# Second batch centred by a TensorE product in banks of its own, and first-batch routing ahead of its norm, in a fused AdaLN transformer kernel

### Which function is being tuned?

```python
o = o @ out_w.T + out_b                     # windowed attention, output product
x = x + ga * (2 * roll(o))                  # gated, added to the stream
h = _layernorm(x, axis=-1) * (1 + cb) + sb  # layer norm, modulated per batch: this is z
# _L1_ffn_ref(h), run LOOPS = 2 times on z:
zn = _rmsnorm(z, norm_w)
combine = _combine_weights(zn, w_macro, w_micro)  # softmaxes, top 2 of 4 groups, top 1 of 2 experts
hdn = silu(einsum('td,efd->tef', zn, w1))         # 8 experts, F = 256
y = einsum('tef,edf->ted', hdn, w2)
z = z + einsum('td,te->td', y, combine)
```

### What was edited?

The output product, mean (now centring) and norm products of the second batch get banks of their own (`quad[3]` for chunk 2, `quad[2]` for chunk 3; the variances still go to `bank[0]` and `bank[1]`). `out_product(2)`, with its bias and addition, moves in front of the first batch's rms norm, and `out_product(3)` waits no longer for that norm's Ln. For chunks 2 and 3 `mean` and `centre_chunk` are replaced by one product with `centre_w` (identity less 1/128), whose result stays in PSUM, read there by the square and by `modulate`. On TensorE four fp16 products that nothing reads (`keep_busy(4)`) stand after `logits` and four more after `first_product(0)`; `turn_weights` goes ahead of `var(4, 2)` and `var(4, 3)`, and `first_product(1)` goes behind them. On ScalarE `exp_logits` goes ahead of the squares and `move_weights` ahead of the last `inv_root` pair. On VectorE steps 0 to 2 of `route` go ahead of `modulate(2)` and `modulate(3)`; steps 3 and 4 stay behind them.

```diff
-        out_bank = [bank[0][:], bank[1][:]]
+        out_bank = [bank[0][:], bank[1][:], quad[3], quad[2]]
+        var_bank = [bank[0][:], bank[1][:]]
...
             def out_product(c):
                 pe.wait_ge(W["o_ready"], 4 * (c + 1))
-                if c >= 2:
-                    pe.wait_ge(W["att_ready"], c - 1)
-                    pe.wait_ge(N["ln"], norm_count(4, "ln", c - 1))
-                mm(out_bank[c % 2], owT[:], oT[:, c * CH:(c + 1) * CH], start=True, stop=True)\
+                if c == 2:
+                    pe.wait_ge(W["v_ready"], NT)
+                if c == 3:
+                    pe.wait_ge(W["pT_ready"], NT)
+                mm(out_bank[c], owT[:], oT[:, c * CH:(c + 1) * CH], start=True, stop=True)\
                     .then_inc(W["att_product"], 1)
...
+            def centre(c):
+                pe.wait_ge(W["x_att"], 6)
+                mm(out_bank[c], centre_w[:], xT[:, c * CH:(c + 1) * CH], start=True, stop=True)\
+                    .then_inc(N["centred"], 1)
+
+            def keep_busy(n):
+                for i in range(n):
+                    mm(bankY[:], w1h[:, 0, 0:P], w1h[:, 0, P:P + CH], start=True, stop=True)
...
+                    need(pe, N["ln"], norm_count(k, "ln", c + 1) - 2)
+                    to = var_bank[c % 2]
...
                 if j == TAIL_AT + 6:
+                    out_product(2)
                     var(4, 0)
                     var(4, 1)
...                                            # TensorE, after the loop
-            out_product(2)
+            pe.wait_ge(W["w_lo"], 4)
             out_product(3)
             logits(0, 0)
-            mean(2)
-            mean(3)
-            pe.wait_ge(W["w_lo"], 4)
+            keep_busy(4)
+            centre(2)
+            centre(3)
             first_product(0)
+            keep_busy(4)
             var(3, 2)
             var(3, 3)
-            first_product(1)
+            turn_weights(0, 0)
+            turn_weights(0, 1)
             var(4, 2)
             var(4, 3)
-            turn_weights(0, 0)
-            turn_weights(0, 1)
+            first_product(1)
             first_product(2)
...                                            # ScalarE
+                of = out_bank[c] if k == 3 and c >= 2 else (xc if k == 3 else z)[:, cs]
+                A(sq[:, cs], of, ACT.Square).then_inc(N["squared"], 1)
...
                 if j == TAIL_AT + 7:
+                    att_biased(2)
                     inv_root(4, 0)
                     inv_root(4, 1)
-            att_biased(2)
             att_biased(3)
             xn_high(0, 0)
             xn_high(0, 1)
+            exp_logits(0, 0)
             square(3, 2)
             square(3, 3)
-            exp_logits(0, 0)
             inv_root(3, 2)
             inv_root(3, 3)
             square(4, 2)
             square(4, 3)
+            move_weights(0, 0)
+            move_weights(0, 1)
             inv_root(4, 2)
             inv_root(4, 3)
-            move_weights(0, 0)
-            move_weights(0, 1)
...                                            # VectorE
-                V.scalar_tensor_tensor(out=xc[:, cs], in0=xc[:, cs], scalar=mod[:, 1, 4, b:b + 1],
+                V.scalar_tensor_tensor(out=xc[:, cs], in0=xc[:, cs] if c < 2 else out_bank[c], scalar=mod[:, 1, 4, b:b + 1],
...
                 if j == TAIL_AT + 7:
+                    add_attention(2)
                     rms(0, 0)
                     rms(0, 1)
-            add_attention(2)
             add_attention(3)
+            route(0, 0, 0)
             xn_low(0, 0)
             xn_low(0, 1)
-            centre_chunk(2)
-            centre_chunk(3)
-            route(0, 0, 0)
             route(0, 0, 1)
+            route(0, 0, 2)
             modulate(2)
             modulate(3)
-            route(0, 0, 2)
             route(0, 0, 3)
             route(0, 0, 4)
```

More of the change, by code:

```diff
@@ L912, in mean @@
                 pe.wait_ge(W["x_att"], (3, 3, 6, 6)[c])
-                mm(out_bank[c % 2], mean_w[:], xT[:, c * CH:(c + 1) * CH], start=True, stop=True).then_inc(N["mean"], 1)
+                mm(out_bank[c], mean_w[:], xT[:, c * CH:(c + 1) * CH], start=True, stop=True).then_inc(N["mean"], 1)
+            def centre(c):
[5 more added lines that the diff above has]
+                    mm(bankY[:], w1h[:, 0, 0:P], w1h[:, 0, P:P + CH], start=True, stop=True)
             def var(k, c):
@@ L917, in var @@
                 if k < 5:
-                    to = out_bank[c % 2]
+                    need(pe, N["ln"], norm_count(k, "ln", c + 1) - 2)
+                    to = var_bank[c % 2]
                 elif c % 2 == 0:
@@ L1232, in att_biased @@
                     act.wait_ge(W["x_att"], (0, 1, 3, 4)[c - 1])
-                A(ffn[:, c % 2, :], out_bank[c % 2], ACT.Identity, bias=ob_v[:]).then_inc(W["att_ready"], 1)
+                A(ffn[:, c % 2, :], out_bank[c], ACT.Identity, bias=ob_v[:]).then_inc(W["att_ready"], 1)
             def square(k, c):
@@ L1243, in square @@
                 cs = slice(c * CH, (c + 1) * CH)
-                A(sq[:, cs], (xc if k == 3 else z)[:, cs], ACT.Square).then_inc(N["squared"], 1)
+                of = out_bank[c] if k == 3 and c >= 2 else (xc if k == 3 else z)[:, cs]
+                A(sq[:, cs], of, ACT.Square).then_inc(N["squared"], 1)
             def inv_root(k, c):
                 cs = slice(c * CH, (c + 1) * CH)
-                bank_v = out_bank[c % 2] if k < 5 else (bankM, bank[1])[c % 2][:]
+                bank_v = var_bank[c % 2] if k < 5 else (bankM, bank[1])[c % 2][:]
                 act.wait_ge(N["var"], norm_count(k, "var", c + 1))
@@ L1647, in centre_chunk @@
                 dve.wait_ge(N["mean"], norm_count(3, "mean", c + 1))
-                V.tensor_tensor(xc[:, cs], xT[:, cs], out_bank[c % 2], ALU.subtract).then_inc(N["centred"], 1)
+                V.tensor_tensor(xc[:, cs], xT[:, cs], out_bank[c], ALU.subtract).then_inc(N["centred"], 1)
             def modulate(c):
```

### What did one profiled run look like?

The page is one execution under the profiler, slowest core; times in us unless marked ns, Lnnn a source line. Parts: engine busy times, 40 slices in busy tenths (PEclk is TensorE's granted clock), DMA queues, the critical chain, the costliest instruction groups (busy, mean ns, idle before and its releaser), DMA issues.

```text
span 704.7 us, 11081 instructions
## 1 busy us (share of the span) xinstructions
PE 617.2 (88%) x4211; PEld 248.5 (35%) x4211; DVE 440.1 (62%) x533; ACT 452.5 (64%) x807; POOL 330.4 (47%) x341
## 2 busy tenths in 40 slices
PE   8798899999999999998886899885989788798996
PEld 6353322322222222222243345431533333343442
DVE  2676757676767676740157657665696577468674
ACT  4564657576767676767444656566767876875774
POOL 3174577778777878787800044001243233233342
PEclk9999999999999999999986999996999999999999
DMA  8213071000000000000030000003306004302501
GB/s 199 56 46 91 1 160 23 2 1 1 1 2 1 2 2 1 1 2 0 1 120 0 0 2 2 3 0 126 115 1 227 14 0 131 110 1 82 174 16 30
DMA packets 21460, 30.79 MB, mean 44 GB/s; under 512 B 4592, under 2 KB 9312, under 8 KB 21024
## 3 DMA queue, kind: packets, MB, share of 16 engines
q1 hardware_dynamic: 21408, 30.09, 15.0%
HBM read 22.55 MB, written 1.18 MB: 34 GB/s over the span
## 4 chain that ended last, share of the span: by engine, by line
PE 54%; DVE 23%; ACT 12%; issue 7%; POOL 3%; DMA 1%; POOLq 0%; ACTq 0%; DVEq 0%
DVE part_max L1476 8%; PE bank L723 7%; PE stT L996 6%; PE bankY L739 6%; PE bank L1011 6%; PE bankM L756 4%; PE stT L690 3%; DVE hid L1780 3%; PE stT L694 3%; DVE part_max L1471 2%; POOL hidh L530 2%; ACT probs L1130 2%; ACT hT L1130 2%; ACT hidh L1330 2%; DVE row_max L1483 1%
## 5 line engine op out<-in xcount | busy, mean ns | idle before, releaser
L1476 DVE TENSOR_REDUCE part_max<-stT 128x4 f32<-128x2048 f32 (+2 forms) x80 | 147.7, 1863 | 72.4 <-PE stT L690 46.6
L530 POOL TENSOR_TENSOR hidh<-hid,hidh 128x1024 f16<-128x1024 f32 x32 | 72.7, 2270 | 182.2 <-ACT hidh L1330 182.2
L1130 ACT ACTIVATE probs<-bank 128x512 f32<-128x512 f32 (+2 forms) x256 | 112.6, 494 | 58.3 <-PE bank L723 56.4
L1011 PE MATMUL bank<-hidh,w2h 128*128 128x512 f16 x384 | 96.4, 388 | 19.0 <-POOL hidh L530 12.7
L723 PE MATMUL bank<-q_st,lat 97*128 97x512 f16 (+3 forms) x384 | 104.2, 336 | 7.1 <-ACT probs L1130 2.1
L996 PE MATMUL stT<-xnh,w1h 128*128 128x512 f16 x384 | 96.9, 390 | 7.1 <-DVE hid L1780 7.1
L1325 ACT ACTIVATE stT<-stT 128x1024 f32<-128x1024 f32 x64 | 64.3, 1006 | 29.4 <-PE stT L996 29.2
L495 POOL TENSOR_TENSOR probs<-probs 128x768 f32<-128x768 f32 (+1 forms) x32 | 67.1, 2098 | 23.2 <-PE bankY L739 23.2
L1330 ACT ACTIVATE hidh<-hid 128x1024 f16<-128x1024 f32 x64 | 66.9, 1045 | 7.0 <-DVE hid L1780 7.0
L723 PEld LDWEIGHTS bank<-q_st,lat 97*128 97x128 f16 x384 | 29.2, 97 | 117.6 <-ACT probs L1130 65.6
L1780 DVE TENSOR_TENSOR hid<-stT,w 128x1024 f32<-128x1024 f32 x32 | 39.1, 1224 | 50.0 <-ACT stT L1325 45.1
(11 more groups left out here) (287 smaller groups left out, 901.5 us busy)
## 6 DMA issues: line engine op xcount, KB each, us to landing
w<-cw_rows SPq DMA_DIRECT2D x32, 256.0 KB, 4.8
cb<-cw_rows SPq DMA_DIRECT2D x32, 256.0 KB, 5.4
q_st<-xc SPq DMA_DIRECT2D x8, 256.0 KB, 5.1
w<-in_w SPq DMA_DIRECT2D x2, 1024.0 KB, 5.7
x_rows<-in_x SPq DMA_DIRECT2D x4, 256.0 KB, 4.6
q_st<-q_hi SPq DMA_DIRECT2D x16, 64.0 KB, 2.0
q_st<-q_hi SPq DMA_DIRECT2D x8, 128.0 KB, 2.4
q_st<-sq SPq DMA_DIRECT2D x4, 256.0 KB, 5.2
```

What stands on the lines that cost most here:

```text
L530: pool.tensor_tensor(hidh[:, u % HH, 1, :], hid[:, u % HB, :], hidh[:, u % HH, 0, :], ALU.subtract)\
L1011: m = mm(bank[q % 2][:], w2h[:, wp, at:at + P], hidh[:, u % HH, hp, f * CH:(f + 1) * CH], start=(e == 0 and n == 0), stop=(e == E1 - 1 and ...
L1130: A(probs_of(t)[:, j, 0:width], bank[e % 2][:, 0:width], ACT.Exp).then_inc(S["exp_done"], 1)
L1476: last = V.tensor_reduce(part_max[:, :, u:u + 1], heads_max[:, :, at:at + width], AX.X, ALU.max)
```

### How fast was the old version?

| | |
|---|---|
| time, median of 3 runs | 705.67 us |
| lowest and highest | 703.53 and 709.74 us |
| the profiled execution's own time | 706.37 us |
| its span | 704.7 us |
| PE busy | 617.2 us (88%) |
| PE weight loads busy | 248.5 us (35%) |
| VectorE busy | 440.1 us (62%) |
| ScalarE busy | 452.5 us (64%) |
| GpSimd busy | 330.4 us (47%) |
| mean granted TensorE clock | 0.961 |

### Did it help?

| | before | after |
|---|---|---|
| median | 705.78 us | 711.94 us |
| lowest and highest | 703.46, 711.69 us | 706.56, 714.79 us |
| the profiled execution's own time | 706.37 us | 712.71 us |
| its span | 704.7 us | 711.0 us |
| mean granted TensorE clock | 0.961 | 0.956 |

Twenty runs of each. The medians differ by 6.2 us.

What follows compares the result with a forecast made beforehand. The bound was the serial stretch from window attention to the first weighing, which waits for the routing weights: 4 to 5 us late, 2 us or so returned, sum 3 us slower, 708.7 us, between 703.5 and 713.5.

Steps and rivals of the forecast that it cites:

- The logits start about 1 us later: On TensorE, out_product(2) goes ahead of the rms variances, so logits start near 464.5 instead of 463.45 and end near 466.6.
- Routing starts almost 3 us earlier: On VectorE, routing follows the logits at once instead of at 469.55 us, as the centring subtractions are off VectorE.
- The lead is lost: TensorE is full until about 473.5 us; modulation done near 478.6, weights near 480.9 against 478.92, 2 us more.
- The inverse roots hold up the silu: On ScalarE the last inverse roots, about 2.6 us, go ahead of the silu, which starts near 489 instead of 483.71.
- The first weighing near 490 us: Before the unit loop, the first weighing of a hidden tile, at 485.21 us before, comes 4 to 5 us late.
- Some 2 us come back: TensorE did more just before, so the products that follow may run at the full clock, giving back 2 us or so.
- What counts is how far the first weighing moves: Only the stretch from window attention's end, about 458 us, to the weighing at 485.21 changes; the unit loop's work stays.
- The strongest way to the other side: Fillers hold the clock high through the norms, modulation near 475, 3 us routing lead survives, silu hides: 703.0 us.

### Why was the prediction right, and where its sum fell short?

The forecast was 708.7 us, 3 us or 0.4% slower, in a range of 703.5 to 713.5. The change costs 5.5 us (ratio 1.0078, interval 1.0059 to 1.0098), with a median of 711.94 us. The direction and the mechanism held. What comes back behind the first weighing was put too high, and a share of the clock in the loops was left out.

The main cause: the first weighing of a hidden tile, which starts the loop of the 64 units, comes 5.4 us later (30.40 instead of 25.04 us after the last weighing of window attention), because of two things. The eight filler products delay the second batch's norm, behind whose modulation two steps of the routing still wait, so the routing weights come late; and the second batch's last inverse roots now stand in front of the silu on ScalarE. With the roots ahead of the weights' turns and moves again and the eight fillers gone, the rest of the change in place, the first chunk of expert outputs was added to z at 55.8 us instead of 61.4 (57.3 in the kernel before), and the time was 706.52 us, 1.0009 of the kernel before (0.9981 to 1.0036). Of the 55.8 about 1.7 us are owed to a clock that was low for a shorter time in that one profile; the rest is level with the kernel before.

**The logits start about 1 us later, near 464.5 us, and end near 466.6: the end right, the start not.** They started at 463.79 instead of 463.45, but took 2.68 us instead of 2.10 and ended at 466.47.

**Routing starts almost 3 us earlier: right.** Its first copy was at 466.51 us instead of 469.55.

**The lead is lost, since TensorE is full until about 473.5 us and two steps of the routing wait behind the modulation: right.** The variances of the second batch started at 473.68 us, VectorE idled for 4.58 us in front of the modulation, which ended at 478.64 us where 478.6 was forecast, and the last write of the weights ended at 480.79 us, where 480.9 was forecast and 478.92 was the time before. The trace of the changed kernel shows both parts:

```profile
476.19 0.75 DVE L1669 SCALAR_TENSOR_TENSOR xc<-stT,mod,rstd 128x512 f32<-128x512 f32 x1 [4.58 <-ACT rstd L1268]
...
480.60 0.19 DVE L1741 TENSOR_TENSOR wts<-st,wts 128x32 f32<-128x32 f32 x1
```

Without the fillers the weights came 1.56 us earlier and the first chunk 2.5 us, and the time was 706.24 us, 1.0000 of the kernel before (0.9973 to 1.0026). With all of the routing ahead of the modulation they were written 6.9 us earlier, but the first weighing came only 2.25 us earlier, as the next term held it; the time was 705.03 us, 1.0004 of the kernel before (0.9970 to 1.0038). With these two steps still behind the modulation, but without fillers and with the roots ahead, nothing was lost, so their place forgoes a gain and makes no loss by itself.

**The inverse roots hold up the silu, which started at 483.71 us hidden under the weights' load, and starts near 489: right.** It started at 489.29. Of the 5.4 us at the first weighing, 2.1 are the later weights and 3.3 the longer way from the weights to the weighing, 9.73 us instead of 6.48. With nothing but this order put into the kernel before, that way grew to 10.20 us and the time rose by 0.70% (0.48 to 0.92), more than the stage explains: the first chunk came 0.9 us later in its profile, or 2.6 if a clock that was high for longer there is taken out, and the low clock in the loops does the rest. With the roots put back ahead in the changed kernel, the first weighing came 2.1 us earlier, held again by the weights' load, and the time was 1.0026 of the kernel before (0.9998 to 1.0054). The times don't say which of the two terms is larger, as undoing either alone left less than 0.3%. The load of the silu's table, 1.28 us, stands behind the roots; in the kernel before it ran from 482.41 us, hidden under the weights' load:

```profile
487.35 0.63 ACT L1268 ACTIVATE rstd<-rstd 128x512 f32<-128x512 f32 x1
...
488.00 1.28 ACT L1341 ACT_TABLE_LOAD   x1
...
489.29 1.93 ACT L1341 ACTIVATE stT<-stT 128x1024 f32<-128x1024 f32 x2
```

The Trainium skill, on the page "ScalarE: Activation LUTs", section "What ACT_TABLE_LOAD costs", gives about 1283 ns for the load and about 1380 ns of drain, 2.66 us for a switch. The load agrees. Of the drain the trace shows nothing: the load starts 0.02 us after the Exp ends and the silu starts 0.01 us after the load, and here the measurement decides.

**The first weighing near 490 us, 4 to 5 us late: right in place, a little more in size.** It came at 490.33 us, 5.1 later, and 5.4 counted from the last weighing of window attention.

**Some 2 us come back, as the next products run at the full clock: mis-sized, 1.2 us.** The twelve passes behind the first weighing took 4.45 us instead of 5.30, and the six behind them 1.29 us in the chain of waits instead of 1.67, together 1.2 us. The granted clock was not high throughout: it was at the lower of its two levels again from about 492 us. The stage, up to the first chunk's addition, thus lost 61.4 - 57.3 = 4.1 us, and not 3. The kernel before with nothing but eight copies on ScalarE in front of the silu, which put 4.3 us more between the weights and the first weighing, took 1.0056 of its time (1.0025 to 1.0088), about 4.0 us: a delay in front of the silu alone costs time, and by the median the loops do not give it back.

**What counts is how far the first weighing moves: right for about 4 us, and what the sum left out is how long the clock is low.** Runs with the same mean granted clock still differ: at 0.961 the kernel before took a median of 706.18 us in 19 runs and the changed one 707.86 and 707.99 us, at 0.956 they took 708.36 (10 runs) and 711.94 us (4), at 0.952 710.79 (2) and 714.67 us (5). So 1.7 to 3.9 us of the loss stand at an equal clock. Beyond that the changed kernel met a low clock more often: 12 of its 20 runs were at 0.957 or lower, and 13 of 55 of the kernel before that ran beside the experiments. The profiles show two places where it can come in.

In the stage itself the products that centre the second batch took 3.51 us in the profile of the kernel before and 3.41 to 3.76 in all five profiles of the changed kernel and its variants, but 1.96 us at the full clock in the two profiles of variants of the kernel before. In those the weights were written 16.87 us after the last weighing of window attention instead of 18.56. If that is the usual case of the kernel before, the loss in the stage is nearer 5.8 us than 4.1, which would account for the 5.5 measured; with three profiles of that order this is an inference and not shown.

In the unit loops near 560 and 620 us the low stretches lasted about 3.4 or about 10.2 us, and the same code took 181.7 us, 182.8 to 184.1 or 186.2 to 186.4 with none, one or both of them long. The profile of the kernel before had none long, that of the changed one had one, which makes its span 2.4 us longer still. Whether an order of the stage makes long stretches likelier isn't settled: the kernel before with the delay alone had none in its one profile, and its runs spread over 8 us.

**The strongest way to the other side was that the fillers hold the clock high: refuted.** Centring took 3.62 us with them and 3.76 without, the variances 1.88 us either way, and the kernel without them was faster, at 706.24 us. The twelve passes behind the first weighing took 2.76 us without them and 4.45 with them.

### What carries over to other kernels?

Work that is moved forward on one engine keeps its lead only if nothing behind it in that engine's list still stands ahead of the result: here three steps of the routing came 3 us early and the last two waited 4.58 us behind another chain. When work is hidden under a load, look at what moving other work in front of it does on that engine's list, with table loads included, for it can turn into what ends last (here the silu came 5.58 us later, and the load that had hidden it began only 1.9 us later). Filler products may do no harm where TensorE would wait anyway, which no run here tried; in a chain that other engines wait for they delay it, here by 1.56 us of the 2.6 us that the eight took, and are to be kept only if the products behind them get shorter by more than that.

### What did the runs show of the hardware?

The centring products ran wholly or mostly at the lower clock in every profile of the changed kernel and its four variants. There TensorE waits 1.75 to 1.97 us in front of the logits, and the centring behind them took 3.41 to 3.76 us in all five profiles. In the kernel before and its two variants that wait is 0.26 us, and two of the three profiles kept the full clock through the means (1.96 us against 3.51). Other things differ between the two groups too, so the wait as the cause is not shown.

A switch of ScalarE's table costs its 1.28 us and no more in these kernels: in all eight profiles each of the 11 loads starts 0.02 us after the instruction before it, and the next starts 0.01 us behind it.

The Trainium skill, on the page "TensorE: Matmul & The Clock Gate", section "What's actually happening", says that the clock gate watches activity in a window that runs free of the kernel, and that when the clock changes therefore varies. The spread of the same code over 181.7 to 186.4 us, with short and long low stretches near the same two places, is in line with it; no run here tests it.
